# Attention with routed experts on one core: turning the weighted sums on VectorE in place of TensorE

### What does this kernel compute?

```python
# x: (16, 512, 128) f32; 16 heads of 8; layernorm, then attention and routed experts, both added to x
xn = layernorm(x)
q, k, v = split(xn @ qkv_w.T)                                # 16 heads, 8 columns each
scores = alpha * tanh(q k^T / beta) + lam * (s s^T) / 2 + lat # s, lat: rank-6 terms of xn
attn = softmax(where(causal, scores, -inf))
out = (attn @ v) merged over the heads @ out_w.T
e = argmax(xn @ Wr.T + br)                                    # one of 8 experts for each token
y = relu(xn @ W1[e].T + b1[e]) @ W2[e].T + b2[e]
return x + out + y
```

### What does the change do?

The first turn becomes a transposing copy on VectorE, from `pv` to `oT`, which turns every 32x32 block in itself; the reciprocal and the division then read `oT` in SBUF, and `pv` is free after the copy. `at` takes an order of columns in which a second transposing copy, from `at` to `aT` at the end of step 5 of the next batch, gives what the projection reads; the rows of the output weights are loaded in that order, by four transfers in place of one. The jobs and functions `turn_outputs`, `take_outputs` and "merge" are gone.

```diff
 F_FROM, F_TO = 2, 14
 assert (F_TO - F_FROM) * 2 * FG == NSLOT
 ATTN_JOBS = [(0, "p", "k"), (0, "m", "codes"), (3, "m", "mixed"), (4, "m", "v"), (9, "p", "q")]
-MERGE_JOBS = [(6, "m", "merge"), (8, "m", "proj")]
+MERGE_JOBS = [(8, "m", "proj")]
+MERGE_STEP = 5
+MIXED_REST = 5
 W_JOBS = [(1, "m", "w0"), (2, "m", "w1"), (4, "m", "w2"), (7, "m", "w3"), (9, "m", "w4"), (11, "m", "w5"), (13, "m", "w6"),
           (15, "m", "w7")]
 F_JOBS = [(1, "m", "fxA"), (4, "p", "h0A"), (5, "p", "h1A"), (9, "m", "h2A"), (10, "p", "y0A"), (10, "m", "y1A"), (13, "m", "y2A"),
...
 HOT_STEPS = {(0, 11): (0, 0), (0, 12): (0, 1), (0, 14): (1, 0), (0, 15): (1, 1), (0, 18): (2, 0), (0, 19): (2, 1),
              (1, 5): (3, 0), (1, 7): (3, 1)}
 IDS_STEP = (1, 10)
-MIXED_REST = 5
 MAXIMA_STEP = NQ * NC - 2
 Y_ADDS = 2
 GATHER_A, GATHER_B = 16, 3
...
                     turn[b, name] = (bank, count[bank])
                     count[bank] += 1
     before[B, 0] = dict(count)
-    for name in ("merge", "proj"):
-        turn[B, name] = ("m", count["m"])
-        count["m"] += 1
+    turn[B, "proj"] = ("m", count["m"])
     return turn, before
...
         partsQ, partsK, partsA = (sb(n, [P, 3, T], BF16) for n in ("partsQ", "partsK", "partsA"))
         partsB = [x[0:LIN0, :] for x in LK]
         at = sb("at", [P, TT, D])
-        rec = sb("rec", [P, TT, QH])
+        rec = sb("rec", [P, T // HP])
         tmax = sb("tmax", [P, T])
         aT = tmax
         mx = sb("mx", [P, H * TT])
...
         raw_full, t_done, lin_full, e_done, m_done = (sem(n) for n in (
             "raw_full", "t_done", "lin_full", "e_done", "m_done"))
-        pv_done, oT_ok, o_full, rec_ok, o_used = (sem(n) for n in ("pv_done", "oT_ok", "o_full", "rec_ok", "o_used"))
+        pv_done, o_used, rec_ok, o_norm, merged = (sem(n) for n in ("pv_done", "o_used", "rec_ok", "o_norm", "merged"))
         full = {"m": sem("misc_full"), "p": sem("alt_full")}
         used = {"m": sem("misc_used"), "p": sem("alt_used")}
         bank_of = {"m": misc, "p": pv}
...
                 pe.wait_ge(m_done, Q * 2 + 2)
                 weigh(Q, [1, 3, 2]).then_inc(pv_done, 1)
-
-            def turn_outputs(Q):
-
-                pe.wait_ge(oT_ok, Q + 1)
-                for t in range(TT):
-                    m = nc.tensor.transpose(pv[:, t * P:(t + 1) * P], oT[:, t * P:(t + 1) * P], ident[:])
-                m.then_inc(o_full, 1)
             def turn_tiles(ps, src, n=TT):
                 for t in range(n):
...
                     for t in range(TT):
                         m = mm(ps[:, t * P:(t + 1) * P], xTr[pn][:, t * P:(t + 1) * P], wqkvT[:, 2 * D:3 * D],
                                start=True, stop=True)
-                elif name == "merge":
-                    pe.wait_ge(o_used, b * NQ)
-                    m = turn_tiles(ps, lambda t: at[:, t, :])
                 elif name == "proj":
-                    merge_bank, merge_n = TURN[b, "merge"]
-                    pe.wait_ge(used[merge_bank], merge_n + 1)
+                    pe.wait_ge(merged, b)
                     for t in range(TT):
                         m = mm(ps[:, t * P:(t + 1) * P], aT[:, t * P:(t + 1) * P], woT[:], start=True, stop=True)
                 elif name[0] == "w":
...
                 turn_tiles(misc, lambda t: lgT[:, t * P:(t + 1) * P]).then_inc(gt_full, 1)
             pe.wait_ge(const_ok, 1)
-            pe.wait_ge(w_in, 96)
+            pe.wait_ge(w_in, 16 * (5 + QH))
             for c in range(3):
                 m = nc.tensor.transpose(misc[:, c * D:(c + 1) * D], wqkv[:, c, :], ident[:])
             m.then_inc(pe_small, 1)
...
                 for name in jobs_at(b, i, "m"):
                     if name == "mixed":
                         job(b, name)
-                if Q > 0 and c == 3:
-                    turn_outputs(Q - 1)
                 for name in jobs_at(b, i, "m"):
                     if name != "mixed":
                         job(b, name)
             weigh_first(B * NQ - 1, BEFORE[B, 0]["p"])
             weigh_others(B * NQ - 1)
-            turn_outputs(B * NQ - 1)
-            job(B, "merge")
             job(B, "proj")
         @block.scalar
...
             for dst, src in (
                 (hx[0:NE6], a["L0_attn_hex_w"]),
                 (hx[HEX0:HEX0 + NE6], a["L0_attn_q6_w"]),
-                (wo, a["L0_attn_out_w"]),
+                *[(wo[:, j * HP:(j + 1) * HP].rearrange("o (s d) -> o s d", s=NQ),
+                   a["L0_attn_out_w"].rearrange("o (s j d) -> j o s d", s=NQ, j=QH)[j]) for j in range(QH)],
                 (wr, a["L0_ffn_Wr"]),
                 (b1, a["L0_ffn_b1"].rearrange("e (c p) -> (e c) p", p=P)),
             ):
...
                     if b > 0:
                         dve.wait_ge(pv_done, b * NQ)
                     v.tensor_copy(V1[pn][:, :, :, 0:HD], ps[:].rearrange("p (t h d) -> p t h d", t=TT, h=H)).then_inc(used[bank], 1)
-                elif name == "merge":
-                    v.tensor_copy(aT[:], ps[:]).then_inc(used[bank], 1)
                 elif name == "proj":
                     zb = z[:, (b - 1) * TT:b * TT, :]
                     v.tensor_tensor(zb, ps[:].rearrange("p (t d) -> p t d", t=TT), zb, ALU.add).then_inc(used[bank], 1)
...
             def take_values(Q):
+                s = Q % NQ
                 dve.wait_ge(pv_done, Q + 1)
-                v.tensor_copy(oT[:], pv[:]).then_inc(oT_ok, 1)
-
-            def take_outputs(Q):
-
-                s = Q % NQ
-                dve.wait_ge(o_full, Q + 1)
-                o = pv[:].rearrange("p (t j r) -> p t j r", t=TT, j=QH)
-                v.reciprocal(rec[:], o[:, :, :, HD]).then_inc(rec_ok, 1)
+                if Q > 0:
+                    dve.wait_ge(o_norm, Q)
+                v.transpose(oT[:], pv[:]).then_inc(o_used, 1)
+                dve.wait_ge(o_used, Q + 1)
+                o = oT[:].rearrange("p (k r) -> p k r", r=HP)
+                v.reciprocal(rec[:], o[:, :, HD]).then_inc(rec_ok, 1)
                 dve.wait_ge(rec_ok, Q + 1)
-                v.tensor_tensor(at[:, :, s * QH * HD:(s + 1) * QH * HD].rearrange("p t (j d) -> p t j d", j=QH),
-                                o[:, :, :, 0:HD],
-                                rec[:].rearrange("p t (j a) -> p t j a", a=1).to_broadcast([P, TT, QH, HD]),
-                                ALU.mult).then_inc(o_used, 1)
+                v.tensor_tensor(at[:].rearrange("p t d -> p (t d)").rearrange("p (k r) -> p k r", r=HP)[:, :, s * HD:(s + 1) * HD],
+                                o[:, :, 0:HD], rec[:].rearrange("p (k a) -> p k a", a=1).to_broadcast([P, T // HP, HD]),
+                                ALU.mult).then_inc(o_norm, 1)
+
+            def merge(b):
+
+                dve.wait_ge(o_norm, b * NQ)
+                v.transpose(aT[:], at[:].rearrange("p t d -> p (t d)")).then_inc(merged, 1)
             def add_back(b):
                 dve.wait_ge(y_in[b % FG], b // FG * 16 + 16)
...
                 if Q > 0:
                     if c == 2:
                         take_values(Q - 1)
-                    if c == 3:
-                        take_outputs(Q - 1)
                 for name in jobs_at(b, i, "m"):
                     if name != "codes":
                         take(b, name)
                 finish(b, [name for name in jobs_at(b, i, "p") + jobs_at(b, i, "m") if name != "mixed"])
+                if i == MERGE_STEP and b > 0:
+                    merge(b)
                 if i == MIXED_REST and b + 1 < B:
                     finish(b, ["mixed"])
                 if i == 2 and b + 1 < B:
...
                 if b == B - 1 and 0 <= i - Y_ADDS < B:
                     add_back(i - Y_ADDS)
             take_values(B * NQ - 1)
-            take_outputs(B * NQ - 1)
-            take(B, "merge")
+            merge(B)
             take(B, "proj")
         @block.gpsimd
```

### What did one profiled run look like?

One profiled execution on the slowest core, in us unless ns is written; L12 is line 12 of the kernel. 1 busy time (PEld: TensorE's weight loads), 2 busy tenths in 40 slices (PEclk: granted clock), 3 DMA queues, 4 the chain that ended last, 5 costly groups with the idle time before them and its releaser, 6 DMA issues.

```text
span 868.1 us, 17783 instructions
## 1 busy us (share of the span) xinstructions
PE 710.7 (82%) x6278; PEld 390.2 (45%) x6278; DVE 459.6 (53%) x1111; ACT 664.1 (76%) x686; POOL 352.5 (41%) x421
## 2 busy tenths in 40 slices
PE   1454674776899999999999999999999999987666
PEld 0132232242464555555555555564646565643222
DVE  5660478764555555554646463646454655542252
ACT  1121564767989898989898988888888889898993
POOL 3559121213345362626353535354445445332221
PEclk9755667899999999999999999999999999998887
DMA  9695264166585858576776757685859586824482
GB/s 231 139 274 186 90 172 145 49 172 166 164 230 170 197 179 208 175 200 194 176 215 151 231 150 221 164 221 166 233 141 238 144 230 158 223 66 104 97 248 71
DMA packets 108106, 151.67 MB, mean 175 GB/s; under 512 B 13092, under 2 KB 77502, under 8 KB 105918
## 3 DMA queue, kind: packets, MB, share of 16 engines
q1 hardware_dynamic: 91320, 132.98, 57.5%
q0 software_dynamic: 4608, 9.45, 4.2%
q10 hardware_dynamic: 12076, 7.97, 3.0%
HBM read 106.29 MB, written 43.44 MB: 172 GB/s over the span
## 4 chain that ended last, share of the span: by engine, by line
PE 59%; DVE 18%; ACT 10%; issue 6%; POOL 6%; DMA 1%; ACTq 0%; POOLq 0%; DVEq 0%
PE pv L376 16%; PE raw L326 10%; ACT S L620 7%; PE misc L476 5%; PE pv L469 5%; PE pv L401 4%; POOL S L1164 3%; DVE rest L738 3%; DVE oT L813 3%; PE misc L406 3%; PE raw L315 3%; ACT raw L608 3%; PE misc L434 2%; POOL hid L1164 2%; PE pv L425 2%
## 5 line engine op out<-in xcount | busy, mean ns | idle before, releaser
L620 ACT ACTIVATE S<-raw,par 128x1024 f32<-128x1024 f32 x320 | 355.4, 1111 | 112.3 <-PE raw L326 111.3
L608 ACT ACTIVATE raw<-raw 128x1024 f32<-128x1024 f32 x320 | 326.0, 1019 | 2.3 <-PE raw L315 2.3
L326 PE MATMUL raw<-QS,LK 63*128 63x512 bf16 (+3 forms) x1024 | 202.0, 309 | 36.7 <-ACT S L620 34.9
L315 PE MATMUL raw<-QS,RK 64*128 64x512 bf16 (+3 forms) x1024 | 202.5, 310 | 1.7 <-issue 1.7
L376 PE MATMUL pv<-S,V 128*9 128x512 f32 (+3 forms) x2048 | 174.1, 460 | 18.9 <-DVE rest L738 9.0
L1179 POOL TENSOR_SCALAR_AFFINE_SELECT S<-S 128x512 f32<-128x512 f32 x64 | 42.5, 663 | 327.5 <-ACT S L620 327.3
L326 PEld LDWEIGHTS raw<-QS,LK 63*128 63x128 f16 x1024 | 73.0, 96 | 163.4 <-ACT S L620 106.9
L813 DVE COPY oT<-pv 128x512 f32<-128x512 f32 x64 | 44.2, 691 | 136.0 <-PE pv L376 135.9
L1212 POOL DMA_INDIRECT y_by_token<-rows,idt x72 | 71.3, 990 | 55.4 <-DVE rows L808 40.8
L1203 POOL DMA_INDIRECT rows<-xn_by_token,gidx x72 | 71.2, 989 | 51.1 <-DVE rows L787 32.9
L376 PEld LDWEIGHTS pv<-S,V 128*9 128x9 f32 x2048 | 44.9, 92 | 81.7 <-issue 78.7
(11 more groups left out here) (222 smaller groups left out, 788.5 us busy)
## 6 DMA issues: line engine op xcount, KB each, us to landing
w<-w_transposed_b SPq DMA_DIRECT2D x72, 320.0 KB, 4.0
w<-w_transposed_b SPq DMA_DIRECT2D x72, 258.0 KB, 3.2
QS<-q_parts SPq DMA_DIRECT2D x48, 256.0 KB, 4.7
RK<-k_parts SPq DMA_DIRECT2D x48, 256.0 KB, 4.3
QS<-a_parts SPq DMA_DIRECT2D x16, 480.0 KB
QS<-ah_parts SPq DMA_DIRECT2D x16, 480.0 KB
q_parts<-partsQ SPq DMA_DIRECT2D x16, 384.0 KB, 3.8
k_parts<-partsK SPq DMA_DIRECT2D x16, 384.0 KB
```

The lines of the kernel that those rows point to most:

```text
L315: m = mm(raw[n % NBUF][:, col:col + T - qs], RK[b % 2][:, h, kt * P:(kt + 1) * P], QS[b % 2][0:RK_ROWS, h, qs:T], start=col // T not in ba ...
L326: yield mm(raw[n % NBUF][:, col:col + T - qs], LK[b % 2][LIN0:ROWS, kt * P:(kt + 1) * P], QS[b % 2][LIN0:ROWS, h, qs:T], start=False, stop ...
L608: nc.scalar.activation(x, x, ACT.Tanh).then_inc(t_done, 1)
L620: nc.scalar.activation(S[:, Q % 2, c, :], raw[n % NBUF][:], ACT.Exp, scale=par[:, 0:1]).then_inc(e_done, 1)
```

### How long did it take before?

| | before |
|---|---|
| median of 3 runs | 871.19 us (870.59 to 871.31) |
| profiled execution, its span | 870.13 us, 868.1 us |
| PE, PEld | 710.7 us (82%), 390.2 us (45%) |
| DVE | 459.6 us (53%) |
| ACT | 664.1 us (76%) |
| POOL | 352.5 us (41%) |
| chain that ended last | PE 59%, DVE 18%, ACT 10% |
| in it, PE pv L401 and DVE oT L813 | 4% and 3% |

### Did it help?

Change in run time: -2.8%.

The changed kernel takes 847.62 us (845.43 to 848.07), before 871.25 us (870.59 to 872.08): a ratio of 0.9723, 95% interval 0.9704 to 0.9743, or 23.6 us less.

A forecast was written before the change was run, and what follows sets the result against it. The kernel was taken to swing between TensorE and ScalarE. Half of TensorE's 49 us (24.5), some 3 in the other four batches and 1.3 at the end summed to 29 us, giving 842.5 us, between 825 and 860.

The forecast's parts named there:

- Half of TensorE's freed 49 us: Twelve expert batches, 240 steps: transposes and TensorE's wait for the copy go, 49 us; half counted as gain, about 24.5 us.
- The rest would be lost: Steps that lose TensorE work, one in five: once they fit under ScalarE's tanh and exponential, further room gains nothing.
- VectorE's transposing copy would last about as long as a plain copy: VectorE, each group: transposing copy replaces a plain one of 691 ns at about equal length; VectorE, 55% busy, has room.
- the way to the slower side: Copy takes several times 691 ns, VectorE delays TensorE, about 1 us per group: some 890 us; slower by over 0.2%: 0.07.
- Some 3 us in the four batches without expert work: Gain of some 3 us claimed in the other four batches, beside the 24.5 us.
- 1.3 us at the end: Kernel's end: both turns lie bare on the chain, 0.67 and 0.64 us, so removing them gains 1.3 us.

### Why the prediction held in its size, and what its sum missed

The main cause of the 23.6 us: the change took the turns of the weighted sums, and the wait for VectorE ahead of them, out of TensorE's program, in steps in which ScalarE was waiting for TensorE. An expert batch (20 steps of the loop; 12 of the 16 batches carry expert work) went from 45.45 to 43.26 us. With transposes that nothing reads put back into TensorE at the same steps, together with the wait, an expert batch took 45.43 us again and the kernel 873.64 us, though VectorE still turned and divided by itself; with the transposes but without the wait it took 44.27 us and 859.07 us. So of the 2.19 us a batch the work alone, put back, costs about 1.0, and the wait on top of it about 1.2: this second part lies at three of the four turns, where TensorE stands idle some 0.3 us each time for VectorE. The wait without the work was not run.

- **Half of TensorE's freed 49 us would come back in the expert batches (24.5 us).** Right: from the first exponential of batch 2 to that of batch 14 (the expert batches are 2 to 13) it was 768.68 - 223.24 = 545.4 us and is 749.75 - 230.35 = 519.4, so 26.0 us came back, 53%. The mechanism is the one forecast, but no row stood behind the half: that it came so near is luck. TensorE's own busy time in these batches fell by 27.7 us (514.3 to 486.6), less than the 39 us that the transposes' own rows make of the 49 (30.2 us in 185 steps, taken over 240).
- **The rest would be lost once the step fits under ScalarE's tanh and exponential.** Right: after three of the four turns the step from one exponential to the next was 2.28 to 2.40 us and is now 1.93 to 1.95 us, with no idle time of ScalarE ahead of the exponential. Two transposes put back at each turn (17.1 us in 420) left eleven of twelve expert batches at 43.3 us and the kernel at 849.42 us, which is within the noise of 847.62.
- **VectorE's transposing copy would last about as long as a plain copy.** Right: 717 ns out of PSUM and 702 in SBUF, for 691 of the plain one; the way to the slower side, a copy several times as long, did not come; its own sum does not come out either, as 1 us for each of 64 groups, less a third of a gain of 29, gives about 925 us and not 890. The Trainium skill, "Vector Engine (DVE) Microarchitecture Reference", section "3.8 The reshape front-end and per-opcode configuration", says that the 32x32 turn is pipelined to one element per cycle and lane; the trace agrees so far as the turn costs 4% over the plain copy.
- **Some 3 us in the four batches without expert work.** Wrong: the first two took 123.67 us and take 125.00, the last two, to the last exponential, 85.90 and 84.75; together 0.2 us more. In these batches the granted clock is not full and differs from trace to trace. At about the same clock batch 14 did get shorter (44.65 us at 0.89 before, 43.24 at 0.88 after), but batch 1 took 60.10 us at 0.84 where it had taken 59.13 at 0.91, and batch 15, to its last exponential, 41.51 at 0.75 where it had taken 41.25 at 0.83. Whether the change lowers the clock there stays open: batch 14 took 41.52 us at 0.96 in the program with the transposes alone put back and 45.57 us at 0.81 in the one with two at each turn.
- **1.3 us at the end.** Somewhat low: after the last exponential 13.5 us went to 11.6.
- **The step that failed: the sum had no term for the start.** The reordered rows of the output weights come in four strided transfers, and TensorE's first matmul waits for them. It moved from 13.28 to 18.96 us and the first exponential from 99.6 to 105.4 us. With one plain transfer in their place the first matmul started at 14.36 us, the first exponential at 101.8 us, and the kernel took 842.68 us, 4.9 us less than with four. That this is nearly the 842.5 forecast for the whole is chance, as the terms above missed on both sides. The four transfers stood in the diff, and the timeline of the first 20 us before shows how little slack their landing has: the first matmul's results, ready at 14.16 us, were taken at 15.21. So 4.7 of the 5.7 us reached the normalisation on GpSimd; the other 1.1 us arise behind it, where the traces of the six kernels differ by up to 1.6 us (82.7 to 84.2) without a cause that was found. Whether it is the longer issue (3.64 us in place of 0.36) or the 2,096 more packets under 512 bytes, which are gone again with one plain transfer, that counts was not separated. The Trainium skill, "DMA: Bandwidth & Descriptors", section "Why small descriptors are slow (HBM only)", puts a fixed overhead on each packet; the runs agree in that the four transfers cost time, but do not show which part is the packets'.

The sum, as the traces have it: 26.0 us in the expert batches, -0.2 in the others, 1.9 at the end, and -5.8 at the start give 22.0 us, the difference of the two spans. The forecast was 24.5, 3, 1.3 and nothing, 29 us in all, against 23.6 between the medians.

### What carries over to other kernels?

Work taken from an engine that shares the limit is worth only the time by which it makes that very step longer than the other engine's pace; read the intervals of the second engine step by step, and stop counting where they reach its own pace (here 1.95 us). Count the wait in front of the work as well: here it was worth about as much as the work, though in the kernel before it was 0.27 us at three turns of a batch. And when a change of layout is paid for in the loads of the weights, look at what waits for those loads and how long it could: here the slack was 1 us, and 4.9 us were lost to the four transfers, a fifth of what the loop had gained.

### What did the runs show of the hardware?

VectorE's transposing copy of 128x512 floats costs 717 ns out of PSUM and 702 from SBUF, hardly more than the plain copy's 691. Four strided transfers of 16 KB took 3.64 us to issue where one of 64 KB took 0.36, and with the one in place of the four the kernel took 842.68 us in place of 847.62. With TensorE busy 93.5 us of 100 in place of 94.4, its granted clock in the expert batches stayed at 1.00, so nothing of the gain was given back there. Outside them the granted clock differs from trace to trace, and the time with it: batch 14, which has no expert work, took 41.52 us at 0.96 and 45.57 us at 0.81 in two programs that differ only in how many transposes TensorE has.
